# K's halves stored apart, one more tile's semantic term on VectorE, and three pieces of work at other places in the order

## The diff under test

K's high half is stored and loaded by itself, ahead of the low half, with a semaphore for each half; ScalarE's next K unit waits for the high half's store, VectorE's for the low half's. Tile 2 joins the tiles whose semantic term VectorE adds. In the second layer `new_scale` moves from before the first tile's low half to behind the row maxima. In the opening of the first layer, the second weight's maxima are turned one K^T unit later and the fourth weight's one K part earlier, and ScalarE splits the fourth weight before it issues the load of the next context.

```diff
--- before.py
+++ after.py
@@ -58,7 +58,7 @@
 LOWEST = -3.0e38
 POOL_LOW = (1, 3, 5)
 VA = 3
-ADDED = (1, 3, 5)
+ADDED = (1, 2, 3, 5)
 TEXT_POOL = (1, 3, 5)
 SLICES = (0, 2, 1, 3, 4, 6, 5, 7)
 
@@ -192,7 +192,8 @@
         qp_in, kp_in, vt_in = ((sem(f"{n}0"), sem(f"{n}1")) for n in ("qp_in", "kp_in", "vt_in"))
         kthl_in = sem("kthl_in")
         row_full, row_free = sem("row_full"), sem("row_free")
-        k_full, k_high, k_low, kw_out = sem("k_full"), sem("k_high"), sem("k_low"), sem("kw_out")
+        k_full, k_high, k_low = sem("k_full"), sem("k_high"), sem("k_low")
+        kw_out = (sem("kw_out_high"), sem("kw_out_low"))
         v_full, v_high, v_low = sem("v_full"), sem("v_high"), sem("v_low")
         units_ok, scale_steps, row_scale, back_ok, zeroed, pads = (sem("units_ok"), sem("scale_steps"), sem("row_scale"),
                                                                    sem("back_ok"), sem("zeroed"), sem("pads"))
@@ -334,13 +335,17 @@
             def place_k(n):
 
                 b, g = n // G % B, n % G
-                sp.wait_ge(k_low, 2 * n + 2)
-                sp.dma_start(kd[b, g, :, :, IPO:KW], khl).then_inc(kw_out, 16)
-                sp.wait_ge(kw_out, 16 * (n + 1))
+                for part, written in enumerate((k_high, k_low)):
+                    sp.wait_ge(written, 2 * n + 2)
+                    sp.dma_start(kd[b, g, :, part, IPO:KW], khl[:, part]).then_inc(kw_out[part], 16)
                 need(sp, s_full, NT * (n - 1))
-                for m, part in enumerate((0, 0, 1)):
+                sp.wait_ge(kw_out[0], 16 * (n + 1))
+                for m in range(2):
                     sp.dma_start(kp[m * D:(m + 1) * D, n % 2],
-                                 kd[b, g, :, part].rearrange("(h d) t -> d h t", h=HG)).then_inc(kp_in[n % 2], 16)
+                                 kd[b, g, :, 0].rearrange("(h d) t -> d h t", h=HG)).then_inc(kp_in[n % 2], 16)
+                sp.wait_ge(kw_out[1], 16 * (n + 1))
+                sp.dma_start(kp[2 * D:3 * D, n % 2],
+                             kd[b, g, :, 1].rearrange("(h d) t -> d h t", h=HG)).then_inc(kp_in[n % 2], 16)
 
             def place_vt(n):
 
@@ -804,9 +809,9 @@
             turn(ts, t_chain, 1, "text")
             for c in range(1, CT):
                 q_tile(0, 1, c)
-            kt_unit(0, 0)
+            kt_unit(0, 0), kt_unit(0, 1)
             weight_turn(0, 1)
-            for g in range(1, G):
+            for g in range(2, G):
                 kt_unit(0, g)
             weight_turn(0, 2)
             vt_unit(0, 0), vt_unit(0, 1)
@@ -817,9 +822,9 @@
             for c in range(2):
                 bank_done(pe, "vt", 0, TT - 1, c)
             pe.wait_ge(w_low, 12)
-            for c in range(2):
-                k_part(0, c, 0, KT)
+            k_part(0, 0, 0, KT)
             weight_turn(0, 3)
+            k_part(0, 1, 0, KT)
             for c in range(2):
                 k_part(1, c, 0, KT)
             odd_unit(0)
@@ -985,7 +990,7 @@
 
                 act.wait_ge(k_full, 2 * n + (c + 1))
                 if c == 0:
-                    need(act, kw_out, 16 * n)
+                    need(act, kw_out[0], 16 * n)
                 a, w = (0, N0) if c == 0 else (N0, N1)
                 nc.scalar.activation(khl[:, 0, a:a + w], banks[c][:, 0:w], ACT.Copy, scale=VSC).then_inc(k_high, 1)
 
@@ -1133,10 +1138,10 @@
             act.wait_ge(kt_out[0], 96)
             act.wait_ge(vt_out[0], 48)
             k_unit(0, 0), k_unit(0, 1)
+            split_weight(0, 3)
             for h in range(2):
                 split_done(act, 0)
                 act.dma_start(raw[:, h * CH:(h + 1) * CH], ctx_d[1][:, h * CH:(h + 1) * CH]).then_inc(ctx_in[h], 16)
-            split_weight(0, 3)
             k_unit(1, 0), k_unit(1, 1)
             odd_unit(0)
             act.wait_ge(pads, 1)
@@ -1513,6 +1518,8 @@
             def k_unit(n, c):
 
                 dve.wait_ge(k_high, 2 * n + (c + 1))
+                if c == 0:
+                    need(dve, kw_out[1], 16 * n)
                 a, w = (0, N0) if c == 0 else (N0, N1)
                 nc.vector.scalar_tensor_tensor(khl[:, 1, a:a + w], banks[c][:, 0:w], VSC, khl[:, 0, a:a + w],
                                                ALU.mult, ALU.subtract).then_inc(k_low, 1)
@@ -1687,8 +1694,6 @@
                     context_scale(i + 1)
                 if l == 0 and g == 2 and i < B - 1:
                     new_scale(r + 1)
-                if ahead and g == 0:
-                    new_scale(r + 1)
                 if ahead and g == 3:
                     probs_put(i + 1)
                 add_semantic(u, 1)
@@ -1700,9 +1705,8 @@
                 if ahead and g == 2:
                     logits(i + 1)
                 add_semantic(u, 2)
-                add_semantic(u, 3) if 2 not in ADDED else None
+                add_semantic(u, 3)
                 prob_low(u, 2)
-                add_semantic(u, 3) if 2 in ADDED else None
                 if ahead and g == 2:
                     text_probs(i + 1)
                 if ahead and g == 4:
@@ -1741,6 +1745,8 @@
                     if not more2:
                         out_tile(l, 0, 1)
                 context_work(8)
+                if ahead and g == 0:
+                    new_scale(r + 1)
                 if l == 0 and i < B - 1 and g == 0:
                     context_max(i + 1)
                 if g == 1 and i < B - 1:
@@ -1764,11 +1770,12 @@
             for k in range(KT):
                 if k not in TEXT_POOL:
                     text_low(k)
-            weight_parts(0, 1, range(4))
+            weight_parts(0, 1, (0, 1))
+            kt_unit(0, 0)
+            weight_parts(0, 1, (2, 3))
             weight_max(0, 1)
-            kt_unit(0, 0)
+            kt_unit(0, 1)
             weight_scale(0, 1)
-            kt_unit(0, 1)
             weight_lows(0, 1, (0, 1))
             weight_parts(0, 2, (0, 1))
             kt_unit(0, 2)
@@ -1803,8 +1810,9 @@
             weight_parts(0, 3, (2, 3))
             weight_max(0, 3)
             q_split(0)
-            k_unit(0, 0), k_unit(0, 1)
+            k_unit(0, 0)
             weight_scale(0, 3)
+            k_unit(0, 1)
             weight_lows(0, 3, range(4))
             k_unit(1, 0), k_unit(1, 1)
             layer_scale(0)
```

## What the kernel has to compute

```python
# layer 0                                          # D = 32, 20 heads
q = x @ Wq.T;  k = text @ Wk.T;  v = text @ Wv.T;  k_ip = ip @ Wk_ip.T;  v_ip = ip @ Wv_ip.T
out = (softmax(q k / sqrt(D)) v + softmax(q k_ip / sqrt(D)) v_ip) @ Wo.T + bo + x
# layer 1, on that output
text_probs = softmax((q @ k_text^T) * scale)       # over all channels, not by head
sem = (text_probs @ text) @ ip^T * scale
ip_probs = softmax(q_h k_ip_h * scale + 0.5 * sem) * spatial_mask
out = (softmax(q_h k_h * scale) v_h + ip_probs v_ip_h) @ Wout + bout + x
```

## Where the time went without the edit

| what | value |
|---|---|
| time, median of 3 runs | 1900.07 us (1899.58 to 1904.18) |
| the profiled execution's own time | 1900.69 us |
| its span | 1898.9 us |
| TensorE matmuls busy | 1824.5 us, 96% |
| VectorE busy | 1166.1 us, 61% |
| ScalarE busy | 780.5 us, 41% |
| GpSimd busy | 431.9 us, 23% |
| TensorE busy in 240 to 920 us (layer 0's windows) | 659.36 of 680 us |
| TensorE busy in 1120 to 1880 us (layer 1's windows) | 748.66 of 760 us |
| VectorE busy in 1120 to 1880 us | 456.82 of 760 us |
| `new_scale` of image 1 in layer 1, ten VectorE instructions | 1165.07 to 1166.66 us |
| one addition of the semantic term on VectorE (L1657) | 0.58 us |

### Profiler output for the unedited kernel

The page is one execution under the profiler, slowest core; times in us unless marked ns, Lnnn a source line. Parts: engine busy times, 40 slices in busy tenths (PEclk is TensorE's granted clock), DMA queues, the critical chain, the costliest instruction groups (busy, mean ns, idle before and its releaser), DMA issues.

```text
span 1898.9 us, 53980 instructions
## 1 busy us (share of the span) xinstructions
PE 1824.5 (96%) x23163; PEld 1462.0 (77%) x23163; DVE 1166.1 (61%) x2905; ACT 780.5 (41%) x1569; POOL 431.9 (23%) x520
## 2 busy tenths in 40 slices
PE   7889999999999999998998999999999999999998
PEld 4567888888888888884576788878787888888884
DVE  5776676767676767555543556566665656565653
ACT  3243454454454545443122334434343434343441
POOL 3032332423332424211000112211111112121120
PEclk9999999999999999999999999999999999999999
DMA  6652343443433433424175122323131413232221
GB/s 264 136 174 64 135 139 115 135 131 105 124 118 113 127 119 109 146 81 168 42 126 183 26 55 80 97 70 103 47 114 42 127 50 101 62 110 60 81 57 44
DMA packets 122311, 198.49 MB, mean 105 GB/s; under 512 B 40424, under 2 KB 109432, under 8 KB 115480
## 3 DMA queue, kind: packets, MB, share of 16 engines
q1 hardware_dynamic: 116600, 164.50, 30.7%
q10 hardware_dynamic: 5472, 30.54, 4.3%
HBM read 133.91 MB, written 60.88 MB: 103 GB/s over the span
## 4 chain that ended last, share of the span: by engine, by line
PE 80%; DVE 8%; DMA 5%; ACT 3%; issue 2%; POOL 2%; SPq 0%; ACTq 0%; DVEq 0%
PE proj L512 53%; PE pv L665 5%; PE proj L478 5%; PE rows L618 4%; PE st L641 4%; PE rows L512 3%; PE st L649 2%; DMA arena<-k_dram 2%; DMA k_dram<-arena 2%; PE rows L619 2%; DVE wparts L1354 1%; DMA cbuf<-w_dram 1%; DVE arena L1376 1%; POOL arena L1267 1%; PE rows L627 1%
## 5 line engine op out<-in xcount | busy, mean ns | idle before, releaser
L512 PE MATMUL proj<-w_hl,cbuf 128*128 128x128 f16 x9600 | 603.2, 219 | 0.7 <-issue 0.7
L512 PE MATMUL proj<-cbuf,w_hl 128*128 128x322 f16 (+1 forms) x3840 | 591.5, 300 | 2.2 <-issue 2.2
L512 PEld LDWEIGHTS proj<-w_hl,cbuf 128*128 128x128 f16 x9600 | 553.4, 98 | 12.5 <-issue 1.3
L512 PEld LDWEIGHTS proj<-cbuf,w_hl 128*128 128x128 f16 x3840 | 367.5, 97 | 166.0 <-issue 3.0
L1267 POOL TENSOR_TENSOR arena<-arena 128x400 f16<-128x400 f32 x240 | 235.2, 980 | 932.1 <-ACT arena L1015 932.1
L1014 ACT ACTIVATE arena<-st,rs 128x400 f16<-128x400 f32 x480 | 287.3, 599 | 323.0 <-PE st L649 128.8
L990 ACT ACTIVATE arena<-proj 128x323 f16<-128x323 f32 (+1 forms) x160 | 70.6, 442 | 542.2 <-PE proj L512 530.8
L1015 ACT ACTIVATE arena<-st,rs 128x400 f32<-128x400 f32 x480 | 286.0, 596 | 0.0
L1562 DVE TENSOR_TENSOR arena<-arena 128x400 f16<-128x400 f32 x240 | 144.6, 602 | 146.6 <-ACT arena L1015 143.3
L665 PEld LDWEIGHTS pv<-arena 128*128 128x128 f16 x4480 | 183.4, 97 | 29.5 <-POOL arena L1267 8.2
L665 PE MATMUL pv<-arena 128*128 128x66 f16 (+1 forms) x4480 | 198.2, 185 | 6.9 <-POOL arena L1267 5.7
(11 more groups left out here) (166 smaller groups left out, 1792.5 us busy)
## 6 DMA issues: line engine op xcount, KB each, us to landing
arena<-k_dram SPq DMA_DIRECT2D x240, 185.2 KB, 3.6
k_dram<-arena SPq DMA_DIRECT2D x80, 322.5 KB, 2.9
c_dram<-cbuf SPq DMA_DIRECT2D x16, 1290.0 KB, 6.4
raw<-ctx_dram SPq DMA_DIRECT2D x14, 1290.0 KB, 7.8
cbuf<-c_dram SPq DMA_DIRECT2D x12, 1290.0 KB
cbuf<-w_dram ACTq DMA_DIRECT2D x24, 640.0 KB, 7.5
arena<-q_dram SPq DMA_DIRECT2D x48, 125.0 KB, 2.6
cbuf<-c_dram ACTq DMA_DIRECT2D x2, 2580.0 KB
```

The source lines that it names most:

```text
L512: mm = nc.tensor.matmul(out, x[a](k), w[b](k), start=(k == 0 and m == 0), stop=(k == KT - 1 and m == 2))
```

## Measured

Change in run time: -0.4%.

| what | before | after |
|---|---|---|
| time, median of 9 runs each | 1901.19 us | 1890.76 us (1888.56 to 1897.26) |
| ratio after to before, 95% interval | | 0.996 (0.9948 to 0.9972) |
| the profiled execution's own time | 1900.69 us | 1896.21 us |
| its span | 1898.9 us | 1894.4 us |
| TensorE matmuls busy | 1824.5 us | 1819.1 us |

The change makes the kernel faster by 0.4%: by the ratio 7.6 us (5.3 to 9.9), where 18.6 were forecast. The two medians lie further apart, 10.4 us. Single executions of one kernel spread over 7 to 9 us here, so the text goes by the ratio and its interval; either figure falls short of the forecast. The profiled execution of after is among the slower of its nine, so its span shows only 4.5 us; the parts are read stage by stage.

A forecast was written before the change was run, and what follows sets the result against it. TensorE, busy for 96% of the span, was taken to bound the kernel where the change acts. The sum was 1900.07 - 12.8 - 6 - 3 + 3 = 1881.3, say 1881.5 us, range 1875 to 1892.

The forecast's parts named there:

- tile 2's removed matmuls: Second layer, tile 2: two 400-column matmuls, 0.34 us in each of forty windows, less 0.8 for transposes; 12.8 us faster.
- the new order of the opening: First layer's opening: TensorE's idle times before the second weight's maxima and the odd unit shrink; 2 + 4 = 6 us.
- K's halves: TensorE's waits for K's rows, 7.0 us in all, should lose about 3, since two of three loads leave earlier.
- the two largest terms: Tile 2 of the second layer, 12.8 us faster net, and the opening, 6 us.
- VectorE's additions: VectorE gets 40 more of 0.58 us; TensorE's 6.0 us of waits for maxima may grow; 3 us with row scales.
- The row scales behind the maxima: Row scales, 1.6 us, now just ahead of the shift's copy; 3 us lost together with VectorE's additions.
- Four of the six: Opening: VectorE's four lows end near 138.5 us, the odd unit starts about 1 us later, against 143.81; 4 us.
- The other half of the opening: TensorE's 1.98 us idle before the second weight's maxima are turned, filled by a K^T unit; 2 us.

## Afterwards

### Why the forecast had the direction right and the size wrong

The forecast was 18.6 us faster; 7.6 us were measured (ratio 0.996, 0.9948 to 0.9972). The main cause of the measured gain is the separate store and load of K's two halves: alone on the kernel before it gave 8.9 us (6.1 to 11.6), and TensorE's wait for K's rows, which come back from DRAM for the row maxima, fell from 7.0 us to 1.0 us there and to 0.3 us in the whole change. The part that was to carry most of the gain, tile 2's removed matmuls, gave 2.9 us when it ran alone (not clear of zero) and about nothing in the whole change, and the new order of the opening gave nothing either. That the median of 1890.76 us still lies within the forecast's 1875 to 1892 us is owed to the width of that range and to K's halves, which gave more than they were forecast to; the gains forecast from the two largest terms did not come.

**The removed matmuls, 12.8 us: the term was right, the sum lacked what they cost elsewhere.** The forecast counted 0.34 us for each of the second layer's windows, less a little for eight further transposes. The windows did lose it, as three of five show (18.71 to 18.37 us, 25.69 to 25.35, and 20.94 to 20.67 with the further transpose). But in ScalarE's program, in one window of each image, its read of the next image's text logits stands behind tile 2's exponentials, which since the change wait for VectorE's addition. That read frees the buffer that TensorE needs for the next transpose. TensorE stood idle 1.06 us there, seven times, 7.4 us by the table of waits. The whole window lost 1.34 us (20.25 measured against 19.25 before less 0.34), 9.4 us over seven images; the trace gives no wait for the remaining 0.28 us. With ScalarE's read put ahead of tile 2's exponentials, and nothing else touched, the window fell to 18.90 us, layer 1's windows from 804.64 to 795.1 us, and the kernel to a ratio of 0.9902, 18.7 us faster than before. This is the step that failed most, a term that the forecast put at nothing: VectorE's additions were priced as load on VectorE and held against TensorE's waits for the row maxima, where they cost nothing (6.0 us of waits before and after); the delay that they put on ScalarE's order was not followed.

**The row scales behind the maxima: a cost that was expected, of about the forecast size.** Ten small VectorE instructions of 1.6 us in all now stand ahead of the copy of the shifts, which tile 0's scores wait for. That window lost 0.41 us, 2.9 us over seven images; with the scales back in their old place it took 18.36 instead of 18.78 us. The forecast had 3 us for this and the additions together.

**K's halves: the mechanism was right, the term too small.** The forecast was 3 us of the 7.0 us that TensorE waited for K's rows. The trace of before happened to show 7.0 us in seven waits; another trace with the same stores, with only tile 2's term moved, showed 11.1 us in ten. Nearly all of it went. Most of it went because two of the three loads leave before the low half has landed: with all loads held until both halves were stored, the wait was 4.9 us again and layer 0's windows took 705.71 instead of 702.3 us. In time that was 2.5 us of the gain lost, with intervals that overlap.

**The opening, 6 us: this step failed.** Four of the six were to come from an earlier start of the odd unit (the V of the odd rows, ahead of which TensorE stood for 6.63 us). The forecast assumed that K's high half would be stored quickly, since the context load stands behind the weight's splits in ScalarE's program. It does, but ScalarE's queue issued it anyway before the splits had run. ScalarE's DMA issues and its first split in after:

```profile
130.21 0.33 ACTq L1144 DMA_DIRECT2D raw<-ctx_dram  x1
130.31 1.35 ACT L915 ACTIVATE w_hl<-cbuf,wscale 128x1280 f16<-128x1280 f32 x1
130.64 0.39 ACTq L1144 DMA_DIRECT2D raw<-ctx_dram  x1
```

The Trainium skill, page "Advanced Engine Details and Errata", section "Sequencer and Instruction Queues", says that the sequencer pushes an engine instruction into a queue, where it waits for its semaphores and resources, and then reads the next one. The trace agrees: with 5.1 us of splits queued, both issues were out by 131.03 us. The load started where it had started (130.56 us before), and K's store ran beside it and took 9.0 us. ScalarE waited 6.0 us for it instead of 4.75, and the odd unit began at 142.90 us instead of 143.81. With the load put behind ScalarE's next K unit, which itself waits for K's store, the store landed within 2.6 us, the odd unit began at 137.68 us and the first window 7.65 us earlier (0.86 of them were ahead already where the edit acts). VectorE's low halves of the fourth weight did end earlier, at 137.6 us instead of 139.8 (138.5 was forecast), but they weren't what ended the wait. The Trainium skill, page "DMA: Bandwidth & Descriptors", section "Issuing engines are not separate DMA queues", says that DMAs started by different engines end up on the same 16 DMA engines and interleave. The trace agrees: beside a load issued by ScalarE, a store issued by SyncE took 9.0 us instead of 2.6.

The other half of the opening, the hole of 1.98 us before the second weight's maxima, was filled, and a longer one opened behind it. TensorE in after:

```profile
72.04 14.41 PE L517 MATMUL proj<-t_hl,arena 128*128 128x308 f16 x96 [3.36 <-DVE arena L1433]
```

Before, the two waits at this place were 1.71 and 0.38 us. ScalarE's K^T unit there waited 2.7 us for the store of an earlier K^T unit to land, which it didn't before; that the work moved forward ran into this store is read from the trace and was not tried by a run. By the start of window 0's K, 0.63 us was left (123.06 against 123.69), and the first turn of the shifts came at 161.08 us instead of 161.15, partly since in this execution TensorE ran the odd unit at the lower clock for longer (9.22 us against 8.38).

**What is left.** Removed matmuls -12.8, logits +9.4, row scales +2.9, K's waits in layer 0 -5.5, opening -0.1 make 6.1 us faster by the traces, where the ratio says 7.6 and the medians 10.4. The term for K is the least certain: the layer's windows took 702.3 to 703.2 us in the five traces of the new form, but 707.76 and 713.47 us in the two of the old form, so it is 4.5 to 11.2 us. The rest differs between traces by spells of the lower clock and by waits on DMA that the change hardly touches: the second opening took 187.51 us before and 187.56 to 192.85 in the others, and layer 1's first window 21.0 to 21.4 us in four traces, before and after among them, and 18.25 or 18.26 us in the other four. In the trace of after the granted clock was 0.50, the lower level, from 1053 to 1059 us, where that window begins; in before it was 0.50 from 1056 to 1062 us. One trace of each kernel can't say more on that.

### What to carry to other kernels

Work taken from the bounding engine and given to an idle one can be paid for in the order of a third engine that waits for it, as here in ScalarE's: follow every instruction behind the one that now waits, and ask which buffers they free. A place behind queued work in ScalarE's program did not hold a DMA back until that work had run; if a transfer has to yield to another, make it wait for the other's semaphore, as the load behind ScalarE's next K unit did. A round trip through DRAM got shorter when the half that was ready first went first and its loads didn't wait for the rest.

### What the runs showed of the hardware

- A DMA issue that stood behind four ScalarE activations (5.1 us of work) in program order was issued at 130.21 us, 0.10 us before the first of them began.
- The store of K's high half (161 KB, the low half's right behind it, three loads of q of 125 KB each just ahead) had landed 2.6 us after its issue without the context load, and 9.0 us after it beside that load of 2.6 MB. The loads of q took 2.6 and 9.3 us.
- The same 48 matmuls of 320 columns took 6.68 us after an idle time of 1.99 us, 9.22 us after one of 6.35 us, and 8.38 us after one of 6.63 us in the kernel before. The granted clock from 143 to 152 us was 0.72 of full in the second case (0.76 in the kernel before), so part of it ran at 1.2 GHz. In the first, it was 1.00 (2.4 GHz) from 136 to 143 us, which holds most of those matmuls:

```profile
143.00:152.00 9.00, 9.00 (x48) 5.52 (x47) 1.57 (x11) 0.52 (x1) 0.00 (x0) 0.72 0.64 157
```

```profile
136.00:143.00 7.00, 5.32 (x40) 3.86 (x41) 3.36 (x15) 0.69 (x2) 0.00 (x0) 1.00 1.04 351
```

(Columns: stretch, us, busy us and count of PE, PEld, DVE, ACT and POOL, granted clock, DMA share, GB/s; after, then with the load held.) The two long idle times on the bounding engine thus cost 1.7 and 2.5 us beyond their length.
